# First loads of a cross-network kernel: fewer and larger transfers, two products ahead of the weight sums, far tiles ahead of half of w1

## The chip, the cores and the metric

One core of a Trainium2 chip runs the whole program. The metric is device time in microseconds (us), the median of three runs. The kernel before takes 518.87 us (518.22 to 518.98).

## The reference

Three layers of a compressed interaction network over x of 512 samples, 32 fields and 32 values. Each layer multiplies every hidden row with every field and contracts the products with a weight matrix:

```python
for i, (W, b) in enumerate(zip(Ws, bs)):
    O = W.shape[0]
    H = h.shape[1]
    z = jnp.einsum('bhd,bmd,ohm->bod', h, x, W.reshape(O, H, F))
    z = jax.nn.relu(z + b[None, :, None])
    if i < n_layers - 1:
        half = O // 2
        h, direct = (z[:, :half, :], z[:, half:, :])
    else:
        direct = z
    directs.append(direct)
out = jnp.concatenate(directs, axis=1)
return jnp.sum(out, axis=-1)
```

W0 is 128 by 32*32, W1 is 128 by 64*32, W2 is 1 by 64*32. The output is 512 by 129. Everything is float32.

## The kernel before, in words

The 512 * 32 columns of (sample, value) are cut into 32 chunks of 512 columns, and two chunks make a pair. For a chunk, the partitions hold 32 fields four times over, each copy rotated differently. So one VectorE product of a tile of fields with a tile of repeated rows makes 128 products of two fields per column, and a TensorE matmul against 128 rows of weights contracts them. Four such tiles make a granule. A chunk has five granules: (i, 0) is layer 0 of chunk i + 1, and (i, 1) to (i, 4) are layer 1 of chunk i. Granules 1 and 3 of a chunk read the near tiles `xn`, granules 2 and 4 the far tiles `xf`; granules 1 and 2 read the first copy of layer 0's output, `h1[:, 0]`, and 3 and 4 the second, `h1[:, 1]`.

A float32 matmul is two rows of the trace. To save TensorE time, some tiles of a granule (`SPLIT`, three or two of four) are instead split: ScalarE writes the rounded part `hi` (`make_hi`, L573), GpSimd the remainder `lo` (L563), and three matmuls of single rows (L288, L289, L300) take the place of the whole one (L283). The weights are split the same way at the start (`w0_hi`, `w1_hi` by ScalarE, `w1_lo` by GpSimd, L557).

ScalarE also drains the accumulators: `leave_hidden0(i, 0)` (L602, two instructions) and `leave_hidden0(i, 1)` (L607, four) write the two copies of layer 0's hidden rows with bias b0 into `h1`.

The first two chunks are special. Their layer 0 is the `opening`: four products of field with field, one at a time (L435), each contracted whole (L326), then a small stack product (L475, L328). W0 comes from memory as two tables, straight and mirrored, and VectorE adds them (`sum_w0`, L424). Between the opening's matmuls TensorE runs `IDLE_PRODUCTS`, matmuls of zeros whose result nobody reads (L319).

Every engine's order is written out by hand, with semaphores between the engines. All loads are issued by SyncE, in the order of its code, on one queue: the first near tiles and W0 in interleaved pieces, the first pair's stack operand `xp`, chunk 1's near tiles, b0, w1 in two halves, chunk 0's far tiles, b1, w2, b2, and then the ring of near and far tiles, each after the granule that frees its place. ScalarE's order in chunk 0 is: `w0_hi`, `leave_hidden0(0, 0)`, `w1_hi` of the first half, `leave_hidden0(0, 1)`, `make_hi(0, 1)`, `w1_hi` of the second half, `make_hi(0, 2)`, and on.

Of the kernel before, what the change touches and what calls it, by code (L numbers as in the profile page):

```python
# [11 lines left out]
P = 128  # L12
FIELDS = 32
# [11 lines left out]
T0 = GROUP + 2  # L25
# [6 lines left out]
XF_RING = 2  # L32


GRANULES = 5
RING = 5

# [10 lines left out]
U_AFTER = 3  # L48


IDLE_PRODUCTS = ((10, 2, 4, 0), (0, 3, 0, 0))


def dve_split(i, j):
# [14 lines left out]
    return 1 + GRANULES * i + j if i >= 0 else 0  # L69


def cin_kernel(nc, x_near, x_far, x_pair, x_cols, w0, b0, w1, b1, w2, b2, ident, pick_b, out):
    chunks = x_near.shape[0] // P
    last = chunks - 1
    pairs = chunks // 2
# [15 lines left out]
    with ExitStack() as ctx:  # L91
# [7 lines left out]
            return ctx.enter_context(nc.semaphore(name))  # L99


        w0s = sb("w0s", [P, T0, 2, P])
        w0a = w0s[:, :, 0, :]
        w1s = sb("w1s", [P, T1, P])
        w0_hi = sb("w0_hi", [P, T0, P], F32R)
        w0_lo = sb("w0_lo", [P, SPLIT[0], P], F32R)
        w1_hi = sb("w1_hi", [P, T1, P], F32R)
        w1_lo = sb("w1_lo", [P, T1, P], F32R)
        w2s = sb("w2s", [P, 2 * FIELDS])
        b0s = sb("b0s", [P, 1])  # L110
        b1s = sb("b1s", [P, 1])
        b2s = sb("b2s", [P, 1])
        idents = sb("idents", [P, P])
        pick_bs = sb("pick_bs", [P, 4])

        xn = sb("xn", [P, XN_RING, NEAR_TILES, CHUNK])

# [29 lines left out]
        prod_d = psum("prod_d", [P, CHUNK])  # L147

        zeros_ready = sem("zeros_ready")
        w0_loaded = [sem(f"w0_loaded{part}") for part in range(3)]  # L150
        w1_loaded = [sem(f"w1_loaded{half}") for half in range(2)]
        b0_loaded = sem("b0_loaded")
        small_loaded = sem("small_loaded")
        final_loaded = sem("final_loaded")
        opening_loaded = [sem(f"opening_loaded{part}") for part in range(3)]
        opening_ready = sem("opening_ready")
        xn_loaded = [sem(f"xn_loaded{place}") for place in range(XN_RING)]
        xf_loaded = [sem(f"xf_loaded{place}") for place in range(XF_RING)]
# [41 lines left out]
        @block.sync  # L200
        def _(sp):
            def load_near(i):
                sp.dma_start(xn[:, i % XN_RING, :, :].rearrange("p t c -> p (t c)"),
                             x_near[i * P:(i + 1) * P, :]).then_inc(xn_loaded[i % XN_RING], 16)

            def load_far(i):
                sp.dma_start(xf[:, i % XF_RING, :, :].rearrange("p t c -> p (t c)"),
                             x_far[i * P:(i + 1) * P, :]).then_inc(xf_loaded[i % XF_RING], 16)

            def load_xt(p):  # L210
                cols = slice(p * BLOCKS * FIELDS, (p + 1) * BLOCKS * FIELDS)
                sp.dma_start(xt[:, p % 2, :], x_cols[:, cols]).then_inc(xt_loaded[p % 2], 16)

            def load_w1(half):
                some = slice(half * T1 // 2, (half + 1) * T1 // 2)
                sp.dma_start(w1s[:, some, :], w1[:, some, :]).then_inc(w1_loaded[half], 16)

            def load_near_part(i, first, stop, loaded):
                sp.dma_start(xn[:, i, first:stop, :].rearrange("p t c -> p (t c)"),  # L219
                             x_near[i * P:(i + 1) * P, first * CHUNK:stop * CHUNK]).then_inc(loaded, 16)  # L220

            def load_w0(part, some):
                sp.dma_start(w0s[:, some, :, :].rearrange("p t k o -> p (t k o)"),  # L223
                             w0[:, 2 * P * some.start:2 * P * some.stop]).then_inc(w0_loaded[part], 16)

            def load_pair(p, rows):
                sp.dma_start(xp[rows, :, :].rearrange("p t c -> p (t c)"),
                             x_pair[p * STACKED + rows.start:p * STACKED + rows.stop, :]).then_inc(xp_loaded, 16)


            load_near_part(0, 0, NEAR + 1, opening_loaded[0])
            load_w0(0, slice(0, 1))
            load_near_part(0, NEAR + 1, NEAR + 2, opening_loaded[1])
            load_w0(1, slice(1, 3))
            load_near_part(0, NEAR + 2, NEAR_TILES, xn_loaded[0])
            load_w0(2, slice(3, T0))
            load_pair(0, slice(0, FIELDS))
            load_near_part(1, 0, NEAR + 1, opening_loaded[2])
            load_near_part(1, NEAR + 1, NEAR_TILES, xn_loaded[1])
            sp.dma_start(b0s[:, :], b0).then_inc(b0_loaded, 16)  # L240
            load_w1(0)
            load_w1(1)
            load_far(0)
            sp.dma_start(b1s[:, :], b1).then_inc(small_loaded, 16)
            sp.dma_start(w2s[:, :], w2).then_inc(small_loaded, 16)
            sp.dma_start(b2s[:, :], b2).then_inc(small_loaded, 16)
            load_near(2)
            load_far(1)
            sp.wait_ge(stack_prod_ready, 1)
            load_pair(1, slice(0, STACKED))  # L250
            load_xt(0)
            load_xt(1)
            sp.dma_start(idents[:, :], ident).then_inc(final_loaded, 16)
            sp.dma_start(pick_bs[:, :], pick_b).then_inc(final_loaded, 16)
            for i in range(chunks):
                if i + XN_RING <= last:
                    sp.wait_ge(prod_ready, number(i, 3) + 1)
                    if i:
                        sp.wait_ge(prod_d_ready, dve_number(i, 3))
                    load_near(i + XN_RING)  # L260
                if i + XF_RING <= last:
                    sp.wait_ge(prod_ready, number(i, 4) + 1)
                    load_far(i + XF_RING)
                if i % 2 and (i + 3) // 2 < pairs:
                    sp.wait_ge(stack_prod_ready, (i + 3) // 2)
                    load_pair((i + 3) // 2, slice(0, STACKED))
                if i % 2 and 3 <= i and (i - 3) // 2 + 2 < pairs:
                    p = (i - 3) // 2
                    sp.wait_ge(v_ready, p + 1)
                    load_xt(p + 2)  # L270
            sp.wait_ge(res_ready, 3)
            sp.dma_start(out.rearrange("(q r) c -> q r c", r=4), res[:, :, :]).then_inc(stored, 16)
            sp.wait_ge(stored, 16)

        @block.tensor
        def _(pe):
# [38 lines left out]
            def opening(i, acc):  # L315

                for t in range(GROUP):
                    for _ in range(IDLE_PRODUCTS[i][t]):
                        pe.matmul(prod_d[:, 0:P], v[:, 0:P], v[:, 0:P], start=True, stop=True)  # L319
                    if i == 0:  # L320
                        pe.wait_ge(w0_summed, (t + 1) // 2 + 1)
                    if t < GROUP - 1:
                        pe.wait_ge(opening_ready, (GROUP - 1) * i + t + 1)
                    else:
                        pe.wait_ge(prod_ready, i + 1)
                    pe.matmul(acc[:, :], w0a[:, t, :], prod[:, i, t, :], start=t == 0, stop=False)  # L326
                pe.wait_ge(stack_prod_ready, 1)
                pe.matmul(acc[:, :], w0a[0:FIELDS, GROUP + i, :], first_stack[:, :], start=False,  # L328
                          stop=True).then_inc(granule_done, 1)
# [23 lines left out]
            for i in range(chunks):  # L353
# [18 lines left out]
                for j in range(1, GRANULES):  # L372
# [9 lines left out]
                    if i == last and j == 2:  # L382

                        pe.wait_ge(h1_ready, 6 * chunks)
                        pe.wait_ge(direct0_ready, chunks)
                        pe.wait_ge(final_loaded, 32)
                        turn(0, pairs)
            pe.wait_ge(v_ready, pairs - 1)
            layer2(pairs - 1)
# [5 lines left out]
        def _(dve):  # L395
# [30 lines left out]
            def opening(i):  # L426

                for t in range(GROUP):
                    if t == 0:
                        dve.wait_ge(opening_loaded[2 * i], 16)  # L430
                    elif i == 0 and t == 1:
                        dve.wait_ge(opening_loaded[1], 16)
                    else:
                        dve.wait_ge(xn_loaded[i], 16)
                    dve.tensor_tensor(prod[:, i, t, :], xn[:, i, NEAR + t, :], xn[:, i, X4, :],  # L435
                                      ALU.mult).then_inc(opening_ready if t < GROUP - 1 else prod_ready, 1)
                    if i == 0 and t == 0:
                        sum_w0(1, slice(1, 3))
                    if i == 0 and t == 2:
                        sum_w0(2, slice(3, T0))  # L440

            def make_stack_product(p):

# [25 lines left out]
                                  v[:, :].rearrange("p (a c m) -> p a c m", c=2, m=FIELDS), AX_X, ALU.add).then_inc(z2_summed, 1)  # L469

            dve.memset(v[:, 0:P], 0.0).then_inc(zeros_ready, 1)
            sum_w0(0, slice(0, 1))
# [94 lines left out]
        def _(act):  # L567
# [62 lines left out]
                               bias=b1s[HALF:P, :]).then_inc(direct1_ready, 1)  # L630

            def leave1(i):
                if i == 0:
                    act.wait_ge(small_loaded, 16 * 3)
                leave_hidden1(i, acc1[i % 2])
                leave_direct1(i, acc1[i % 2])

# [13 lines left out]
            act.wait_ge(w0_summed, 3)  # L651
            act.activation(w0_hi[:, :, :], w0a[:, :, :], ACT.Copy).then_inc(w_hi_ready, 1)
            act.wait_ge(b0_loaded, 16)
            leave_hidden0(0, 0)
            for i in range(chunks):
                if i == 0:
# [117 lines left out]
```

## Time and profile before

| | |
|---|---|
| median of three runs | 518.87 us (518.22 to 518.98) |
| the profiled execution's own time | 518.28 us |
| its span, first to last instruction | 516.5 us |
| busy: TensorE, GpSimd, ScalarE, VectorE | 507.9, 480.6, 457.4, 454.6 us |
| granted TensorE clock, mean | 0.999 of full speed |
| moved by DMA | 86.18 MB in 15436 packets |

The span is the time from the first instruction to the last of the profiled execution; 1.78 us of its own time lie around the span. Times in the trace count from the span's start. "Idle before" is an engine's idle time just ahead of an instruction, with what ended it. A wait for several semaphores is put down to the one that came last by the profile.

### The profile page before, as it was taken

The page shows a single profiled execution, that of the slowest core. Times are in us where ns is not written, and L with a number is a line of the kernel's source. Part 1 is how long each engine was busy: PE and PEld are TensorE (multiplying, and loading weights), DVE is VectorE, ACT ScalarE, POOL GpSimd, SP SyncE. Part 2 cuts the span into 40 slices and gives each one's busy share as a digit, 9 for nine tenths or more (in the row PEclk, how much of TensorE's full clock was granted, in tenths as well). Part 3 has the DMA queues.
Part 4 walks back from the last instruction along what each step waited for, and adds up shares of the span by engine and source line. Part 5 has one row for each costly group of instructions (what it writes and reads, how often), then busy time and mean ns, then how long its engine had stood idle before and what let it go on. Part 6 is the DMA issues. An engine that isn't in the chain of part 4 may idle for free.

```text
span 516.5 us, 5766 instructions
## 1 busy us (share of the span) xinstructions
PE 507.9 (98%) x1959; PEld 357.8 (69%) x1959; DVE 454.6 (88%) x379; ACT 457.4 (89%) x574; POOL 480.6 (93%) x167
## 2 busy tenths in 40 slices
PE   8999999999999999999999999999999999999996
PEld 5456776777777777777777777777777777677774
DVE  4999898989989899898989989899898989989782
ACT  1899999999999999999899998989989898998871
POOL 1599999999999999999999999999999999999982
PEclk9999999999999999999999999999999999999999
DMA  8955464343645424464443546424364442542000
GB/s 293 380 198 204 184 225 180 118 153 140 225 183 213 152 109 168 175 225 183 163 147 111 212 183 225 173 111 145 162 225 183 187 151 99 195 183 91 1 0 20
DMA packets 15436, 86.18 MB, mean 167 GB/s; under 512 B 2416, under 2 KB 4720, under 8 KB 7472
## 3 DMA queue, kind: packets, MB, share of 16 engines
q1 hardware_dynamic: 15408, 85.83, 45.2%
q8 instruction: 15, 0.25, 0.2%
q14 instruction: 13, 0.11, 0.1%
HBM read 85.56 MB, written 0.26 MB: 166 GB/s over the span
## 4 chain that ended last, share of the span: by engine, by line
PE 89%; DVE 3%; DMA 2%; issue 2%; ACT 1%; SPq 1%; DVEq 0%; ACTq 0%
PE acc L283 25%; PE acc L289 18%; PE acc L288 17%; PE acc L300 17%; PE acc L294 3%; PE acc L293 3%; PE acc L296 3%; PE u L337 3%; DVE prod L400 3%; DMA xf<-in_x_far 2%; PE acc L366 1%; ACT h L607 1%; SPq L219 0%; ACT hi L573 0%; SPq L223 0%
## 5 line engine op out<-in xcount | busy, mean ns | idle before, releaser
L563 POOL TENSOR_TENSOR lo<-prod,hi 128x1536 fp32r<-128x1536 f32 (+2 forms) x158 | 474.3, 3041 | 11.2 <-ACT hi L573 10.4
L288 PE MATMUL acc<-hi,w_hi 128*128 128x512 f32 x407 | 223.1, 548 | 0.0
L573 ACT ACTIVATE hi<-prod 128x1536 fp32r<-128x1536 f32 (+2 forms) x158 | 202.7, 1298 | 12.5 <-DVE prod L400 11.6
L289 PE MATMUL acc<-hi,w_lo 128*128 128x512 f32 x407 | 160.6, 394 | 0.0
L400 DVE TENSOR_TENSOR prod<-xf,h 128x2048 f32<-128x2048 f32 x64 | 146.1, 2283 | 1.6 <-ACT h L607 1.1
L283 PE MATMUL acc<-prod,w1s 128*128 128x512 f32 x266 | 135.8, 596 | 0.4 <-issue 0.4
L400 DVE TENSOR_TENSOR prod<-xn,h 128x1536 f32<-128x1536 f32 (+1 forms) x64 | 113.0, 1766 | 18.9 <-ACT h L607 16.7
L300 PE MATMUL acc<-lo,w_hi 128*128 128x512 f32 x407 | 120.0, 394 | 0.7 <-POOL lo L563 0.7
L288 PEld LDWEIGHTS acc<-hi,w_hi 128*128 128x128 f32 x407 | 76.7, 188 | 48.5 <-issue 33.8
L289 PEld LDWEIGHTS acc<-hi,w_lo 128*128 128x128 f32 x407 | 76.7, 188 | 48.4 <-issue 37.6
L300 PEld LDWEIGHTS acc<-lo,w_hi 128*128 128x128 f32 x407 | 76.7, 189 | 19.8 <-POOL lo L563 1.1
L607 ACT ACTIVATE h<-acc,b0s 32x512 f32<-32x512 f32 x124 | 79.9, 644 | 3.1
L400 DVE TENSOR_TENSOR prod<-xn,shared 128x2048 f32<-128x2048 f32 x30 | 68.3, 2278 | 0.0
L414 DVE TENSOR_TENSOR lo_d<-prod_d,hi_d 128x512 fp32r<-128x512 f32 x62 | 42.6, 687 | 21.1 <-ACT hi_d L578 21.1
L283 PEld LDWEIGHTS acc<-prod,w1s 128*128 128x128 f32 x266 | 48.9, 189 | 13.8 <-issue 4.4
L602 ACT ACTIVATE h<-acc,b0s 64x512 f32<-64x512 f32 x62 | 40.1, 647 | 16.3 <-PE acc L366 13.1
L408 DVE TENSOR_TENSOR prod_d<-xn,h 128x512 f32<-128x512 f32 x62 | 42.7, 689 | 0.0
L578 ACT ACTIVATE hi_d<-prod_d 128x512 fp32r<-128x512 f32 x62 | 36.8, 593 | 1.1
L283 PE MATMUL acc<-prod,w0s 128*128 128x512 f32 x60 | 30.7, 594 | 1.0 <-ACT h L607 1.0
L623 ACT ACTIVATE h<-acc,b1s 64x512 f32<-64x512 f32 (+1 forms) x33 | 21.8, 663 | 5.9 <-PE acc L300 5.6
L294 PE MATMUL acc<-hi_d,w_lo 128*128 128x512 f32 x62 | 25.0, 403 | 0.0
L293 PE MATMUL acc<-hi_d,w_hi 128*128 128x512 f32 x62 | 24.5, 396 | 0.0
(55 smaller groups left out, 311.4 us busy)
## 6 DMA issues: line engine op xcount, KB each, us to landing
xn<-in_x_near SPq DMA_DIRECT2D x30, 1280.0 KB, 5.4
xf<-in_x_far SPq DMA_DIRECT2D x32, 1024.0 KB, 6.6
xp<-in_x_pair SPq DMA_DIRECT2D x15, 384.0 KB, 7.6
xt<-in_x_cols SPq DMA_DIRECT2D x16, 128.0 KB, 7.5
xn<-in_x_near SPq DMA_DIRECT2D x3, 512.0 KB, 5.9
w1s<-in_w SPq DMA_DIRECT2D x2, 512.0 KB, 9.4
xn<-in_x_near SPq DMA_DIRECT2D x1, 768.0 KB, 9.2
w0s<-in_w SPq DMA_DIRECT2D x1, 384.0 KB, 6.9
```

What stands on the lines that cost most here:

```text
L283: mm = pe.matmul(acc[:, :], w[t], prod[:, place, t, :], start=closes[0] and t == parts, stop=closes[1] and not parts and t == GROUP - 1)
L288: pe.matmul(acc[:, :], w_hi[t], hi[:, place, t, :], start=False, stop=False)
L289: pe.matmul(acc[:, :], w_lo[t], hi[:, place, t, :], start=False, stop=False)
L294: pe.matmul(acc[:, :], w_lo[whole], hi_d[:, at, :], start=False, stop=False)
L300: mm = pe.matmul(acc[:, :], w_hi[t], lo[:, place, t, :], start=False, stop=closes[1] and t == parts - 1)
L400: dve.tensor_tensor(prod[:, n % RING, 0:whole, :], fields[:, 0:whole, :], by.unsqueeze(1).broadcast_to([P, whole, CHUNK]), ALU.mult).then_ ...
L408: dve.tensor_tensor(prod_d[:, :], fields[:, GROUP - 1, :], by, ALU.mult).then_inc(prod_d_ready, 1)
L414: dve.tensor_tensor(lo_d[:, dve_place(j), :], prod_d[:, :], hi_d[:, dve_place(j), :].bitcast(F32), ALU.subtract).then_inc(lo_d_ready, 1)
L563: pool.tensor_tensor(lo[:, place, some, :], prod[:, place, some, :], hi[:, place, some, :].bitcast(F32), ALU.subtract).then_inc(lo_ready, 1)
L573: act.activation(hi[:, n % RING, some, :], prod[:, n % RING, some, :], ACT.Copy).then_inc(hi_ready, 1)
L602: act.activation(h1[half * HALF:(half + 1) * HALF, 0, :], acc[0:HALF, :], ACT.Relu, bias=b0s[0:HALF, :]).then_inc(h1_ready, 1)
L607: act.activation(h1[q * FIELDS:(q + 1) * FIELDS, 1, :], acc[of, :], ACT.Relu, bias=b0s[of, :]).then_inc(h1_ready, 1)
```

## The change

The first loads are fewer and larger. b0, b1, b2, w2 and pick_b are columns of the array w0 (7 + 64 = 71 more columns, so a row has 1607 numbers in place of 1536) and arrive with it. W0 comes in two pieces in place of three, chunk 0's near tiles in two in place of three. VectorE makes two products ahead of the sums of W0. The far tiles of chunk 0 are loaded ahead of w1's second half. The idle products are placed differently.

```diff
-IDLE_PRODUCTS = ((10, 2, 4, 0), (0, 3, 0, 0))
+IDLE_PRODUCTS = ((13, 0, 2, 0), (0, 2, 0, 0))
...
-        w0s = sb("w0s", [P, T0, 2, P])
+        w0_small = sb("w0_small", [P, 2 * P * T0 + SMALL])
+        w0s = w0_small[:, 0:2 * P * T0].rearrange("p (t k o) -> p t k o", k=2, o=P)
         w0a = w0s[:, :, 0, :]
+        small = w0_small[:, 2 * P * T0:]
+        b0s, b1s, b2s = (small[:, k:k + 1] for k in range(3))
+        w2s = small[:, 3:3 + 2 * FIELDS]
+        pick_bs = small[:, 3 + 2 * FIELDS:]
...
-            load_near_part(0, 0, NEAR + 1, opening_loaded[0])
-            load_w0(0, slice(0, 1))
-            load_near_part(0, NEAR + 1, NEAR + 2, opening_loaded[1])
-            load_w0(1, slice(1, 3))
+            load_near_part(0, 0, NEAR + 2, opening_loaded[0])
+            load_w0(0, 0, 2 * P * 2)
+            load_w0(1, 2 * P * 2, 2 * P * T0 + SMALL)
             load_near_part(0, NEAR + 2, NEAR_TILES, xn_loaded[0])
-            load_w0(2, slice(3, T0))
             load_pair(0, slice(0, FIELDS))
-            load_near_part(1, 0, NEAR + 1, opening_loaded[2])
+            load_near_part(1, 0, NEAR + 1, opening_loaded[1])
             load_near_part(1, NEAR + 1, NEAR_TILES, xn_loaded[1])
-            sp.dma_start(b0s[:, :], b0).then_inc(b0_loaded, 16)
             load_w1(0)
+            load_far(0)
             load_w1(1)
-            load_far(0)
-            sp.dma_start(b1s[:, :], b1).then_inc(small_loaded, 16)
-            sp.dma_start(w2s[:, :], w2).then_inc(small_loaded, 16)
-            sp.dma_start(b2s[:, :], b2).then_inc(small_loaded, 16)
             load_near(2)
...
                 for t in range(GROUP):
-                    if t == 0:
-                        dve.wait_ge(opening_loaded[2 * i], 16)
-                    elif i == 0 and t == 1:
-                        dve.wait_ge(opening_loaded[1], 16)
+                    if t < 2 - i:
+                        dve.wait_ge(opening_loaded[i], 16)
                     else:
                         dve.wait_ge(xn_loaded[i], 16)
                     dve.tensor_tensor(prod[:, i, t, :], xn[:, i, NEAR + t, :], xn[:, i, X4, :],
                                       ALU.mult).then_inc(opening_ready if t < GROUP - 1 else prod_ready, 1)
-                    if i == 0 and t == 0:
-                        sum_w0(1, slice(1, 3))
-                    if i == 0 and t == 2:
-                        sum_w0(2, slice(3, T0))
+                    if i == 0 and t == 1:
+                        sum_w0(0, slice(0, 2))
+                        sum_w0(1, slice(2, T0))
...
-            act.wait_ge(b0_loaded, 16)
             leave_hidden0(0, 0)
```

The next two pieces show SyncE's queue, from the first load to the last before it first waits, before and then in the change. `in_w` is the array that is loaded, w0, w1 or w2; `w_small` is the tile that holds W0 and the small inputs.

```order
L219 DMA xn<-in_x_near 128x1024
L223 DMA w0s<-in_w 128x256
L219 DMA xn<-in_x_near 128x512
L223 DMA w0s<-in_w 128x512
L219 DMA xn<-in_x_near 128x1024
L223 DMA w0s<-in_w 128x768
L227 DMA xp<-in_x_pair 32x1024
L219 DMA xn<-in_x_near 128x1024
L219 DMA xn<-in_x_near 128x1536
L240 DMA b0s<-in_b 128x1
L216 DMA w1s<-in_w 128x1024 x2
L207 DMA xf<-in_x_far 128x2048
```

```order
L220 DMA xn<-in_x_near 128x1536
L224 DMA w_small<-in_w 128x512
L224 DMA w_small<-in_w 128x1095
L220 DMA xn<-in_x_near 128x1024
L227 DMA xp<-in_x_pair 32x1024
L220 DMA xn<-in_x_near 128x1024
L220 DMA xn<-in_x_near 128x1536
L217 DMA w1s<-in_w 128x1024
L208 DMA xf<-in_x_far 128x2048
L217 DMA w1s<-in_w 128x1024
```

The far tiles move from thirteenth place to ninth, and one half of w1 moves behind them. VectorE's opening, before and then in the change:

```order
L424 TENSOR_TENSOR w0s<-w0s 128x128 [waits w0_loaded0]
L435 TENSOR_TENSOR prod<-xn 128x512 [waits opening_loaded0]
L424 TENSOR_TENSOR w0s<-w0s 128x2x128 [waits w0_loaded1]
L435 TENSOR_TENSOR prod<-xn 128x512 [waits opening_loaded1]
L435 TENSOR_TENSOR prod<-xn 128x512 [waits xn_loaded0]
L424 TENSOR_TENSOR w0s<-w0s 128x3x128 [waits w0_loaded2]
L435 TENSOR_TENSOR prod<-xn 128x512 [waits xn_loaded0]
L475 TENSOR_TENSOR h<-xp 32x512 [waits xp_loaded]
```

```order
L426 TENSOR_TENSOR prod<-xn 128x512 [waits opening_loaded0] x2
L417 TENSOR_TENSOR w_small<-w_small 128x2x128 [waits w0_loaded0]
L417 TENSOR_TENSOR w_small<-w_small 128x4x128 [waits w0_loaded1]
L426 TENSOR_TENSOR prod<-xn 128x512 [waits xn_loaded0] x2
L464 TENSOR_TENSOR h<-xp 32x512 [waits xp_loaded]
```

Before, the fourth product stands behind a sum that waits for W0's last piece. In the change both sums stand ahead of the third product, and the third and fourth stand behind the near tiles' last piece alone.

## Rows read from the trace of the kernel before

**Rows 1.** Windows: us, busy PE, PEld, DVE, ACT, POOL, then clock, DMA share, GB/s

```profile
100.00:200.00 100.00, 100.00 (x389) 71.30 (x388) 92.42 (x78) 93.82 (x117) 98.71 (x34) 1.00 0.50 185
```

**Rows 2.** Timeline, 20 to 50 us: start, us, engine, line, instruction, [idle before <-releaser]

```profile
27.81 1.49 ACT L573 ACTIVATE hi<-prod 128x1536 fp32r<-128x1536 f32 x1 [0.89 <-DVE prod L400]
...
45.21 1.06 ACT L573 ACTIVATE hi<-prod 128x1024 fp32r<-128x1024 f32 x1 [0.17 <-DVE prod L400]
...
49.63 1.13 PE L283 MATMUL acc<-prod,w0s 128*128 128x512 f32 x2 [1.03 <-ACT h L607]
```

**Rows 3.** The chain of waits, 0 to 50 us: start, us, what

```profile
7.05 11.75 DMA xf<-in_x_far
...
18.89 2.30 DVE prod L400
```

**Rows 4.** Timeline, 0 to 14 us: the opening's last pieces on VectorE

```profile
10.01 0.56 DVE L424 TENSOR_TENSOR w0s<-w0s 128x384 f32<-128x384 f32 x1 [0.79 <-DMA w0s<-in_w]
...
10.49 0.68 DVE L435 TENSOR_TENSOR prod<-xn 128x512 f32<-128x512 f32 x1
...
11.09 0.67 DVE L475 TENSOR_TENSOR h<-xp 32x512 f32<-32x512 f32 x1
```

**Rows 5.** Timeline, 13.5 to 45 us: VectorE and ScalarE from the opening into layer 1

```profile
12.93 2.63 DVE L435 TENSOR_TENSOR prod<-xn 128x512 f32<-128x512 f32 x4
...
15.48 2.28 DVE L400 TENSOR_TENSOR prod<-xn,h 128x2048 f32<-128x2048 f32 x1
...
16.16 2.65 ACT L607 ACTIVATE h<-acc,b0s 32x512 f32<-32x512 f32 x4
...
18.89 2.29 DVE L400 TENSOR_TENSOR prod<-xf,h 128x2048 f32<-128x2048 f32 x1 [1.14 <-ACT h L607]
...
19.27 1.04 ACT L649 ACTIVATE w_hi<-w1s 128x1024 fp32r<-128x1024 f32 x1
...
21.10 2.28 DVE L400 TENSOR_TENSOR prod<-xn,h 128x2048 f32<-128x2048 f32 x1
21.21 1.06 ACT L573 ACTIVATE hi<-prod 128x1024 fp32r<-128x1024 f32 x1 [0.90 <-DVE prod L400]
```

**Rows 6.** DMA issues in windows of under 1 us: line, KB each, us to landing

```profile
xn<-in_x_near SPq DMA_DIRECT2D x1, 256.0 KB, 3.8
...
w0s<-in_w SPq DMA_DIRECT2D x1, 256.0 KB, 5.1
...
xn<-in_x_near SPq DMA_DIRECT2D x1, 512.0 KB, 5.9
...
w0s<-in_w SPq DMA_DIRECT2D x1, 384.0 KB, 6.9
```

**Rows 7.** Timeline of SyncE: when those four loads are issued

```profile
1.65 0.42 SPq L219 DMA_DIRECT2D xn<-in_x_near  x1
2.11 0.43 SPq L223 DMA_DIRECT2D w0s<-in_w  x1
2.59 0.43 SPq L219 DMA_DIRECT2D xn<-in_x_near  x1
3.06 0.43 SPq L223 DMA_DIRECT2D w0s<-in_w  x1
```

**Rows 8.** Timeline, 0 to 14 us: the opening on TensorE and ScalarE

```profile
5.97 1.53 PE L326 MATMUL acc<-prod,w0s 128*128 128x512 f32 x2 [0.28 <-DVE prod L435]
...
12.35 1.12 PE L328 MATMUL acc<-h,w0s 32*128 32x512 f32 x2
...
13.83 0.65 ACT L602 ACTIVATE h<-acc,b0s 64x512 f32<-64x512 f32 x1 [2.38 <-DMA b0s<-in_b]
```

**Rows 9.** Timeline, 500 to 516.5 us: the last matmul

```profile
513.07 0.39 PE L392 MATMUL shared<-pick_bs,v 128*128 128x4 f32 x2 [0.73 <-DVE v L542]
```

**Rows 10.** Windows behind it, columns as in rows 1

```profile
514.00:515.00 1.00, 0.00 (x0) 0.00 (x0) 0.00 (x0) 0.00 (x0) 0.00 (x0) 1.00 0.44 175
515.00:516.00 1.00, 0.00 (x0) 0.00 (x0) 0.00 (x0) 0.00 (x0) 0.00 (x0) 0.72 0.23 89
```

More of the change, by code:

```diff
@@ L32 @@
 XF_RING = 2
+SMALL = 3 + 2 * FIELDS + 4
 GRANULES = 5
@@ L69, in granule, with cin_kernel @@
     return 1 + GRANULES * i + j if i >= 0 else 0
-def cin_kernel(nc, x_near, x_far, x_pair, x_cols, w0, b0, w1, b1, w2, b2, ident, pick_b, out):
+def cin_kernel(nc, x_near, x_far, x_pair, x_cols, w0, w1, ident, out):
     chunks = x_near.shape[0] // P
@@ L108, in cin_kernel @@
         w1_lo = sb("w1_lo", [P, T1, P], F32R)
[L109 to L112, printed above, removed]
         idents = sb("idents", [P, P])
-        pick_bs = sb("pick_bs", [P, 4])
         xn = sb("xn", [P, XN_RING, NEAR_TILES, CHUNK])
@@ L149, in cin_kernel @@
         zeros_ready = sem("zeros_ready")
-        w0_loaded = [sem(f"w0_loaded{part}") for part in range(3)]
+        w0_loaded = [sem(f"w0_loaded{part}") for part in range(2)]
         w1_loaded = [sem(f"w1_loaded{half}") for half in range(2)]
-        b0_loaded = sem("b0_loaded")
-        small_loaded = sem("small_loaded")
         final_loaded = sem("final_loaded")
-        opening_loaded = [sem(f"opening_loaded{part}") for part in range(3)]
+        opening_loaded = [sem(f"opening_loaded{part}") for part in range(2)]
         opening_ready = sem("opening_ready")
@@ L220, in load_near_part, with load_w0 @@
                              x_near[i * P:(i + 1) * P, first * CHUNK:stop * CHUNK]).then_inc(loaded, 16)
-            def load_w0(part, some):
-                sp.dma_start(w0s[:, some, :, :].rearrange("p t k o -> p (t k o)"),
-                             w0[:, 2 * P * some.start:2 * P * some.stop]).then_inc(w0_loaded[part], 16)
+            def load_w0(part, first, stop):
+                sp.dma_start(w0_small[:, first:stop], w0[:, first:stop]).then_inc(w0_loaded[part], 16)
             def load_pair(p, rows):
@@ L253, in _ @@
             sp.dma_start(idents[:, :], ident).then_inc(final_loaded, 16)
-            sp.dma_start(pick_bs[:, :], pick_b).then_inc(final_loaded, 16)
             for i in range(chunks):
@@ L320, in opening @@
                     if i == 0:
-                        pe.wait_ge(w0_summed, (t + 1) // 2 + 1)
+                        pe.wait_ge(w0_summed, t // 2 + 1)
                     if t < GROUP - 1:
@@ L385, in _ @@
                         pe.wait_ge(direct0_ready, chunks)
-                        pe.wait_ge(final_loaded, 32)
+                        pe.wait_ge(final_loaded, 16)
                         turn(0, pairs)
@@ L471, in _ @@
             dve.memset(v[:, 0:P], 0.0).then_inc(zeros_ready, 1)
-            sum_w0(0, slice(0, 1))
             opening(0)
@@ L632, in leave1 @@
             def leave1(i):
-                if i == 0:
-                    act.wait_ge(small_loaded, 16 * 3)
                 leave_hidden1(i, acc1[i % 2])
@@ L649, in w1_hi_half @@
                 act.activation(w1_hi[:, some, :], w1s[:, some, :], ACT.Copy).then_inc(w_hi_ready, 1)
-            act.wait_ge(w0_summed, 3)
+            act.wait_ge(w0_summed, 2)
             act.activation(w0_hi[:, :, :], w0a[:, :, :], ACT.Copy).then_inc(w_hi_ready, 1)
-            act.wait_ge(b0_loaded, 16)
             leave_hidden0(0, 0)
@@ L759 @@
     pick_b = np.repeat(np.eye(4, dtype=np.float32), d, axis=0)
+    b2 = np.broadcast_to(np.asarray(L0_rec_b2).reshape(1, 1), (P, 1))
+    w0 = np.concatenate([np.stack([straight, mirrored], axis=2).reshape(P, -1), np.asarray(L0_rec_b0).reshape(P, 1),
+                         np.asarray(L0_rec_b1).reshape(P, 1), b2, w2.reshape(P, 2 * fields), pick_b], axis=1)
     arrays = {
-        "x_near": x_near, "x_far": x_far, "x_pair": x_pair, "x_cols": x_cols, "w0": np.ascontiguousarray(np.stack([straight, mirrored], axis=2)).reshape(P, -1),
-        "b0": np.asarray(L0_rec_b0).reshape(P, 1), "w1": w1, "b1": np.asarray(L0_rec_b1).reshape(P, 1),
-        "w2": w2.reshape(P, 2 * fields), "b2": np.ascontiguousarray(np.broadcast_to(np.asarray(L0_rec_b2).reshape(1, 1), (P, 1))),
-        "ident": ident, "pick_b": pick_b,
+        "x_near": x_near, "x_far": x_far, "x_pair": x_pair, "x_cols": x_cols, "w0": np.ascontiguousarray(w0), "w1": w1,
+        "ident": ident,
     }
```

## The prediction

> **What bounds the kernel now.** I read the windows first. In the steady part TensorE is busy all 100 us of 100, GpSimd 98.7, the others less [rows 1]: TensorE sets the pace, and the change touches none of its work there. So the end moves only if the moment moves from which TensorE never waits again. The timeline gives that moment: at 49.63 us TensorE has stood idle for 1.03 us and starts behind ScalarE's drain of layer 0 [rows 2]. After it no wait of TensorE on another engine is left until the last chunk. Then I followed the chain of waits back from there. It goes over ScalarE, released at 45.21 by a VectorE product [rows 2], and over VectorE and ScalarE by turns down to the product of granule (0, 2), which starts at 18.89, and to the load of chunk 0's far tiles, issued at 7.05 and landed 11.75 us later, at 18.80 [rows 3]. That is what bounds the start: VectorE ended granule (0, 1) at 17.76 and sat idle 1.14 us [rows 5]. The page puts this idle time down to ScalarE's drain (16.16 to 18.81), but (0, 2) reads the first copy of the hidden rows, drained earlier; the drain and the load ended 0.01 us apart, and the load is the one that (0, 2) needs.
>
> The rule for the sum: each us by which (0, 2) starts earlier reaches 49.63, and so the end, unless another engine on the way lacks slack. TensorE has its own slack of 1.03 us there.
>
> **The far tiles' move, in bytes.** A row of the order gives 4 bytes a number, so the queue up to W0's last piece holds 512 + 128 + 256 + 256 + 512 + 384 = 2048 KB, landed at 3.06 + 6.9 = 9.96 [rows 6, 7]. Up to the far tiles it is 5504.5 KB, landed at 18.80. The stretch between runs at 3456.5 / 8.84 = 391 KB/us. In the change the far tiles have 512 KB of w1 and b0 no longer ahead of them, and 35.5 KB of small columns more: 5027.5 KB in all. At that rate they land 477 / 391 = 1.22 us earlier, at 17.58. Issuing is not what delays them: they wait nearly 12 us in the queue, and a load's issue takes 0.43 [rows 7]. So the six loads that are gone save nothing by their number as such; what counts is their place and their rate.
>
> **The opening.** VectorE runs without a gap from 10.01, when it begins the last sum of W0, to 17.76 [rows 4, 5]. Now it waits for the near tiles' last piece instead, ahead of the third product; call the product's start S. From the fourth product's start to (0, 1) it is 15.48 - 10.49 = 4.99 us before and after [rows 4, 5]. Ahead of it stands one product more, 0.65 (four take 2.63, the last 0.68) [rows 5]. Granule (0, 1) takes 21.10 - 18.89 = 2.21 as any of them. So VectorE can start (0, 2) at S + 7.85. The two sums lie ahead of S, under the load. The sum of W0's four tiles would take 0.69, one step of 0.13 more than the 0.56 of three.
>
> When is S? The near tiles' last piece has 2083.5 KB up to its end, 35.5 more than the 2048 that landed at 9.96: at 391 KB/us that is 10.05. But the first loads ran below that rate. The loads landed at 1.65 + 3.8 = 5.45, 7.21, 8.49 and 9.96 [rows 6, 7], so 256 KB of W0 took 1.76 us (145 KB/us), 512 KB of near tiles 1.28 (400), 384 KB of W0 1.47 (261). The first 768 KB would land at 5.45 - 128 / 391 = 5.12. Bound from below: all the rest at 391, 5.12 + 1315.5 / 391 = 8.48. Bound from above: each kind at its own rate, 5.12 + 1.76 + 547.5 / 261 + 1.28 = 10.26. I take 9.8, the 10.05 by bytes less 0.25 for four loads with longer rows in place of six; nearer to the upper end, since that end and the 10.05 rest on the same kinds of load. With 0.05 for the start, S = 9.85, and VectorE is ready for (0, 2) at 17.70. The far tiles gain the same 0.25 and land at 17.33. So they are no longer late; VectorE's own chain is. **(0, 2) starts 18.89 - 17.70 = 1.19 us earlier.**
>
> The Trainium skill, page "DMA: Bandwidth & Descriptors", section "How a descriptor splits into AXI transactions", speaks against the merged rows: a descriptor that starts off a 256-byte boundary also fetches the bytes below its start. W0's rows are now 6428 bytes apart. Worked out from the page as an estimate, up to 8 beats more on the 137 of a 4380-byte row, 6% of 547.5 KB; the gain would be about 0.1 us smaller. No row of before has such a load.
>
> **What lies beside it.** b0's load held ScalarE's first drain until 13.83, while TensorE ended the stack matmul at 12.35 + 1.12 = 13.47 [rows 8]. b0 now comes with W0. TensorE takes the third product at 10.6 and has three matmuls to the end of the stack product, 1.12 at most each [rows 8], so by 14.0 at the latest; their ends overlap, and I take 13.6. The two drains of 0.65 run from 13.7 to 15.0. VectorE wants it at 15.49. Worth nothing by itself, since 0.5 us of slack covers it. ScalarE then goes on without a gap: w1's first half, four drains, `make_hi(0, 1)`, w1's second half. It began the last of these 5.44 us after the drains' start (19.27 - 13.83), so it begins that near 19.1 and ends near 20.2. The second half lands at 18.80 + 35 / 391 - 0.25 = 18.6, in time by half a us. `make_hi(0, 2)` starts at 20.2 in place of 21.21 [rows 5], 1.0 earlier, 0.2 short of VectorE's gain; the 0.89 us that ScalarE idles ahead of 27.81 [rows 2] takes that up. GpSimd's stream hangs on that `make_hi` and moves by 1.0; TensorE's slack covers the rest. One idle product less in chunk 1 shortens TensorE's own work by less than a matmul there, nothing on the path.
>
> **The sum.** The profiled execution took 518.28 us, 516.5 of them span. 518.28 - 1.19 = 517.09. The median of before stands 0.59 above the profiled execution, so I forecast 517.09 + 0.59 = 517.68, say **517.7 us**. About 0.2%, 1.04 us, is what a measurement of this kernel tells from no change; the forecast lies just beyond it.
>
> **Rivals.**
>
> *The first loads run at full rate.* S is then 8.53 and (0, 2) at 16.38, behind the far tiles' 16.01. Gain 2.51, 516.4 us. For it: six loads become four, and later ones of the same kinds ran at 391 KB/us. Against it: near tiles reached 400 in the opening too, only W0 did not, and W0 is still there. Chance 0.12.
>
> *The wait goes to w1's second half on ScalarE.* It is now last of the three and holds `make_hi(0, 2)` and all that follows it in ScalarE's order. It decides from a landing of 19.1. If it lands at 20.3, its 1.04 us push `make_hi(0, 2)` to 21.4, 0.2 later than before; with the 0.89 of idle time ScalarE is 0.7 early at 27.81, and that is all that passes: 518.2. For it: only half a us of slack. Against it: its bytes end where the far tiles' ended, at 18.9 without any gain of rate. Chance 0.20, with all other ways in which the gain is cut to under 0.7 on the way.
>
> *W0's merged rows are slow, and the opening starts late: slower.* At the slowest rate of rows 6 and 7 for all of W0, 803.5 / 145 = 5.54 us, the near tiles' last piece lands at 5.12 + 5.54 + 1.28 = 11.94, and (0, 2) starts at 11.99 + 7.85 = 19.84, 0.95 later than before: 519.8. It decides from S = 11.04. For it: W0 was slow twice. Against it: the second time, with longer rows, it was nearly twice as fast. Chance 0.07.
>
> *TensorE's clock falls in the opening: slower.* No idle product now stands between the second matmul and the last two; W0's first piece would land near 5.12 + 1.76 = 6.9 and be summed by 7.4; two matmuls of 1.12 bring TensorE to 9.6, and after two idle products it waits for the third product, until 10.6: up to 1 us of idleness. Near the start a matmul of two rows took 1.53 us against 1.12 later [rows 8], so each slow row costs 0.41. Six of them up to the stack matmul make the first drain end at 15.0 + 2.5 = 17.5, and (0, 2) starts near 19.7: 519.7. Against it: after the last matmul (ended 513.46) the granted clock was still 1.00 up to 515 and fell only in the next us [rows 9, 10]. Chance 0.04. The Trainium skill, page "TensorE: Matmul & The Clock Gate", section "Part 1: The HAM clock gate", calls the slow clock the default, which activity releases; the end of this trace, 0.72 behind the last matmul, agrees.
>
> **How the numbers follow.** My forecast, a gain of 0.7 to 1.9 us around 1.19, has 0.57, the rivals 0.12, 0.20, 0.07 and 0.04. The range of 516.6 to 519.0 leaves out most of the two slow cases and the far end of the fast one, some 0.15. Faster by over 0.2% (under 517.83) are the fast rival and 0.43 of the forecast's 0.57: 0.55. Slower by over 0.2% (over 519.91) is what lies beyond the prices of the two slow rivals, 0.06. The rest, 0.39, is within 0.2%.
>
> **What would show it.** Right: the third product (now L426) starts at 9.5 to 10.2; the far product of (0, 2) near 17.7 with no idle time ahead of it; the far tiles land before it; w1's second half rounds at 19.1 without waiting for its load; TensorE's last early wait on ScalarE ends near 48.4. Wrong: the third product after 11.04; a wait for w1 ahead of `make_hi(0, 2)`; matmuls of 1.5 us after 9.6; or TensorE without its wait near 49, which would mean that something else held it there.

## The result, and the profile after

The changed kernel takes 515.33 us (515.27 to 515.41), the kernel before 518.67 in the same comparison: a ratio of 0.9936, 95% interval 0.9919 to 0.9954. That is 3.3 us less. The forecast was 517.7, 1.19 less than the 518.87 it started from, and its range ended at 516.6. The profiled execution took 515.27 us with a span of 513.5.

The start first. The four engines in the timeline, 8 to 18 us, of the changed kernel (start, us, engine, line, instruction, idle before):

```profile
8.86 0.99 POOL L538 TENSOR_TENSOR w_lo<-w_small,w_hi 128x384 fp32r<-128x384 f32 x1 [8.42 <-ACT w_hi L639]
9.00 2.00 DVE L426 TENSOR_TENSOR prod<-xn 128x512 f32<-128x512 f32 x2 [1.09 <-DMA xn<-in_x_near]
...
10.55 1.96 PE L319 MATMUL acc<-prod,w_small 128*128 128x512 f32 x4 [1.23 <-DVE prod L426]
...
11.63 0.41 DVE L468 TENSOR_TENSOR w_hi<-w_small,w_hi 32x256 fp32r<-32x256 f32 x1
...
13.59 1.33 ACT L591 ACTIVATE h<-acc,w_small 64x512 f32<-64x512 f32 x2 [4.81 <-PE acc L321]
...
14.95 2.29 DVE L393 TENSOR_TENSOR prod<-xn,h 128x2048 f32<-128x2048 f32 x1 [0.38 <-ACT h L591]
...
17.15 2.28 DVE L393 TENSOR_TENSOR prod<-xf,h 128x2048 f32<-128x2048 f32 x1
```

The third product starts at 9.00 in place of the forecast 9.85. It and the fourth take 2.00 us; the first and second, from 5.21 on, take 1.29. Granule (0, 2) starts at 17.15 with no idle time ahead of it, 1.74 us earlier than before [rows 5]; 1.19 was forecast. The chain of waits, 0 to 50 us, of the same kernel:

```profile
2.11 6.87 DMA xn<-in_x_near
...
9.00 1.41 DVE prod L426
...
10.55 1.96 PE acc L319 x4
...
47.88 1.13 PE acc L276 x2
```

The far tiles are gone from it. It now begins with the near tiles' last piece and runs over TensorE and ScalarE's drains. TensorE's last early wait ends at 47.88, 1.75 us earlier than the 49.63 of before [rows 2], so the whole gain of the start arrives there. But the span is 3.0 us shorter. The other 1.25 us come later, where TensorE never waits. The stack matmul, one a chunk, shows it. In the timeline of TensorE, its second and its last, first of the kernel before:

```profile
52.69 0.40 PE L366 MATMUL acc<-stack,w_hi 96*128 96x512 f32 x1
484.44 0.39 PE L366 MATMUL acc<-stack,w_hi 96*128 96x512 f32 x1
```

and of the changed one:

```profile
50.93 0.40 PE L359 MATMUL acc<-stack,w_hi 96*128 96x512 f32 x1
481.58 0.40 PE L359 MATMUL acc<-stack,w_hi 96*128 96x512 f32 x1
```

Between them lie 14 pairs of chunks: 431.75 / 14 = 30.84 us a pair before, 430.65 / 14 = 30.76 after. TensorE does the same instructions, without a wait, in 1.10 us less. I call this number, the distance of those two rows over 14, **the pace**. Groups by line and form, 100 to 480 us, say which instructions; the kernel before:

```profile
L283 PE MATMUL acc<-prod,w1s 128*128 128x512 f32 x200 | 102.8, 595 | 0.0
...
L294 PE MATMUL acc<-hi_d,w_lo 128*128 128x512 f32 x50 | 20.2, 404 | 0.0
L293 PE MATMUL acc<-hi_d,w_hi 128*128 128x512 f32 x50 | 19.8, 396 | 0.0
L296 PE MATMUL acc<-lo_d,w_hi 128*128 128x512 f32 x50 | 19.8, 395 | 0.0
```

and the changed kernel:

```profile
L276 PE MATMUL acc<-prod,w1s 128*128 128x512 f32 x198 | 101.7, 595 | 0.0
L287 PE MATMUL acc<-hi_d,w_lo 128*128 128x512 f32 x50 | 19.7, 394 | 0.0
L289 PE MATMUL acc<-lo_d,w_hi 128*128 128x512 f32 x50 | 19.5, 389 | 0.0
L286 PE MATMUL acc<-hi_d,w_hi 128*128 128x512 f32 x49 | 19.2, 391 | 0.0
```

Whole matmuls, two rows each, keep their 595 ns. The single-row matmuls of these three groups are 5 to 10 ns shorter; the three larger groups, on `hi` and `lo`, move by 1 or 2 ns, not all the same way (L288 548 to 550, L289 395 to 393, L300 393 to 392). What the change did to them is in the tile list: the space of five small inputs shrank from 384 to 288 bytes, and it lies behind W0 and in front of all other weights now, so every tile behind W0 moved.

### The profile page after: what moved, and what is told of

Its sections match the earlier page's. It is cut to its first block, busy times and chain, and to the rows that moved or that the text cites. A ratio compares the mean times of both kernels' runs of the same rounds, so it can differ in the third digit from the quotient of the medians.

```text
span 513.5 us, 5748 instructions
## 1 busy us (share of the span) xinstructions
PE 505.1 (98%) x1955; PEld 356.4 (69%) x1955; DVE 454.3 (88%) x378; ACT 457.6 (89%) x574; POOL 480.2 (94%) x167
## 4 chain that ended last, share of the span: by engine, by line
PE 90%; DVE 3%; ACT 3%; issue 1%; DMA 1%; SPq 0%; DVEq 0%; ACTq 0%
PE acc L276 25%; PE acc L281 18%; PE acc L282 18%; PE acc L293 17%; PE acc L287 3%; PE acc L286 3%; PE u L330 3%; PE acc L289 3%; DVE prod L393 2%; DMA xn<-in_x_near 1%; PE acc L359 1%; ACT h L596 1%; ACT hi L562 0%; PE acc L319 0%; ACT w_hi L636 0%
## 5 line engine op out<-in xcount | busy, mean ns | idle before, releaser
L596 ACT ACTIVATE h<-acc,w_small 32x512 f32<-32x512 f32 x124 | 79.9, 644 | 3.2
L591 ACT ACTIVATE h<-acc,w_small 64x512 f32<-64x512 f32 x62 | 40.1, 646 | 15.9 <-PE acc L359 10.3
L276 PE MATMUL acc<-prod,w_small 128*128 128x512 f32 x60 | 30.7, 593 | 0.6 <-ACT h L596 0.6
L612 ACT ACTIVATE h<-acc,w_small 64x512 f32<-64x512 f32 (+1 forms) x33 | 21.7, 662 | 5.9 <-PE acc L293 5.5
```

The source lines that it names most:

```text
L276: mm = pe.matmul(acc[:, :], w[t], prod[:, place, t, :], start=closes[0] and t == parts, stop=closes[1] and not parts and t == GROUP - 1)
L591: act.activation(h1[half * HALF:(half + 1) * HALF, 0, :], acc[0:HALF, :], ACT.Relu, bias=b0s[0:HALF, :]).then_inc(h1_ready, 1)
L596: act.activation(h1[q * FIELDS:(q + 1) * FIELDS, 1, :], acc[of, :], ACT.Relu, bias=b0s[of, :]).then_inc(h1_ready, 1)
```

## The experiments

The theory after the result: 1.75 us from the start, by the far tiles' place and by the loads, and 1.1 us from the places of tiles. A ratio is given to the kernel before, measured beside each run.

**Which part of the places? e1 and e2.** e1 is the kernel before with

```diff
-        b0s = sb("b0s", [P, 1])
-        b1s = sb("b1s", [P, 1])
-        b2s = sb("b2s", [P, 1])
-        pick_bs = sb("pick_bs", [P, 4])
+        tiny = sb("tiny", [P, 7])
+        b0s, b1s, b2s = (tiny[:, k:k + 1] for k in range(3))
+        pick_bs = tiny[:, 3:7]
```

> The kernel before, with b0, b1, b2 and pick_b as columns of one tile, so that every tile from xn on lies 96 bytes lower, as in the changed kernel; loads and order untouched. Addresses theory (matmuls that read tiles at the lower addresses take a few ns less, the weights' places don't matter): the stack matmuls of the steady part stand 30.76 us apart by pairs of chunks in place of 30.84, the start of layer 1 at 49.63 does not move, and the time falls by 1.1 to 1.3 us, to 517.4. Rival one (the steady gain comes from the start, through another phase between the engines): no change, 518.7. Rival two (it comes from where the weights lie, which don't move here): no change either, and the matmuls on hi_d keep their 404 ns.

Measured: 518.91 us, ratio 1.0004 (0.9995 to 1.0013), pace 30.85. Nothing gained: the lower tiles alone are not it. Two rivals stood, phase and the weights' places. e2 is the changed kernel with `pad = sb("pad", [P, 24])` behind `idents`.

> The changed kernel with an unused tile of 96 bytes a partition behind idents, so that xn and all behind it lie where they lay before; the weights stay moved. Addresses theory: pairs of chunks 30.84 us apart again, start of layer 1 at 47.88 as in the changed kernel, time up by 1.1 to 1.3 us to 516.5. Rivals one and two (phase, weights' places): 515.3, unchanged.

Measured: 519.45 us, ratio 1.0014 (1.0005 to 1.0023): 4 us lost by an unused tile of 96 bytes, three times what I expected. (0, 2) starts at 17.31, as good as in the changed kernel. The loss is in the pace:

```profile
51.10 0.40 PE L360 MATMUL acc<-stack,w_hi 96*128 96x512 f32 x1
485.65 0.40 PE L360 MATMUL acc<-stack,w_hi 96*128 96x512 f32 x1
```

434.55 / 14 = 31.04 us a pair. So places matter, but not by the simple rule that I had.

**The far tiles' place alone. e3 and e4.** e3 is the kernel before with `load_far(0)` ahead of `load_w1(1)`; e4 the changed kernel with the two in the old order.

> The kernel before with the far tiles of chunk 0 loaded ahead of w1's second half, nothing else. Theory (the far tiles' landing alone bounds granule (0, 2)): they land near 17.5, (0, 2) starts at VectorE's 17.7, 1.2 us earlier, and the end comes 1.1 to 1.2 us earlier, 517.5. Rival (ScalarE's rounding of w1's second half takes over): less than 0.7 us, with a wait for w1 ahead of the rounding.

Measured: 517.52 us, ratio 0.9977 (0.9969 to 0.9986), 1.25 us less than the 518.77 beside it. (0, 2) starts at 17.79 behind (0, 1) without idle time:

```profile
15.60 2.28 DVE L400 TENSOR_TENSOR prod<-xn,h 128x2048 f32<-128x2048 f32 x1
17.79 2.28 DVE L400 TENSOR_TENSOR prod<-xf,h 128x2048 f32<-128x2048 f32 x1
```

> The changed kernel with w1's second half ahead of the far tiles, as before. Theory: the far tiles land 1.2 us later, near 17.5, so (0, 2) starts near 17.55 in place of 17.15 and the end comes 0.4 us later, 515.7: in the changed kernel the order of the two loads is worth only 0.4. Rival (the order is most of the gain): 1.2 us later, 516.5.

Measured: 515.97 us, ratio 0.9945 (0.9933 to 0.9957). The far tiles are late again, and (0, 2) waits for them, from 17.3 to 17.91:

```profile
17.91 2.29 DVE L393 TENSOR_TENSOR prod<-xf,h 128x2048 f32<-128x2048 f32 x1 [0.60 <-DMA xf<-in_x_far]
```

That is 0.5 to 0.6 us against the changed kernel, near the 0.4 expected. The order of the two loads is worth 1.2 us where the opening is as it was, and half that in the changed kernel, whose other loads land earlier.

**Is the pace drawn anew? e5 to e8.** e5 is the changed kernel again; e6, e7 and e8 have the padding of e2 with 32, 64 and 512 bytes.

> The changed kernel again, not an instruction changed. Addresses theory (what e1 and e2 left of it: the starts of single-row matmuls depend on where weights and moving tiles lie together): pairs of chunks 30.76 us apart again, 515.3. Rival (the pace is drawn anew with each load of a program or each start, and 515.3 was a lucky draw): another period, up to 31.04, and up to 519.

> The changed kernel with 32 unused bytes a partition behind idents (xn at 52672 in place of 52640). Addresses theory by parity of 64 bytes (in the changed kernel weights and moving tiles all begin 32 bytes off a multiple of 64; with 96 bytes of padding the moving tiles alone began on one): as with 96 bytes, pairs 31.04 us apart, 519.4. Addresses theory without that parity: some third value. Rival (drawn anew): no order among the runs.

> The changed kernel with 64 unused bytes behind idents. Addresses theory by parity of 64 bytes: unchanged, 30.76 us a pair, 515.3. Without that parity, or drawn anew: some other value between 515.3 and 519.5.

> The changed kernel with 512 unused bytes behind idents. Addresses theory by any parity up to 512 bytes: unchanged, 515.3. Drawn anew: another value.

Measured: 515.45, 517.09, 514.37 and 515.39 us; ratios 0.9937 (0.9925 to 0.9950), 0.9970 (0.9959 to 0.9982), 0.9915 (0.9902 to 0.9929) and 0.9938 (0.9925 to 0.9950); pace 30.76, 30.88, 30.68 and 30.76. The pace is no draw: it repeats to 0.003 us in e5 and with 512 bytes. The parity of 64 bytes is wrong too: 32 bytes gave another value than 96, and 64 bytes gave a faster kernel than the changed one.

**Whose place? e9, e10, e13.** e9 is the kernel before with a tile of 64 bytes behind `pick_bs`. e10 is the kernel before with the small inputs in w0's rows, and nothing else of the change. e13 is the changed kernel with 96 unused bytes in front of `w0_small`, so that all its tiles move together.

> The kernel before with 64 unused bytes a partition behind pick_b's tile, nothing else: xn and all behind it 64 bytes higher. So far the pace went by how the tiles from xn on lie against the weights, in bytes over a multiple of 128: 0 gave 30.84 and 30.76 us a pair of chunks, 32 gave 30.85 and 30.88, 64 gave 30.68, 96 gave 31.04. Theory (the distance of the two decides): about 30.7 us a pair, start unchanged at 49.63, time down by 1.5 to 2.3 us, near 516.8. Rival (the tiles' own place decides, 96 over a multiple of 128 being best): a place of 64 gave 30.88 in the changed kernel with 32 bytes of padding, so up by 0.5, near 519.2.

Measured: 520.35 us, ratio 1.0034 (1.0021 to 1.0046), pace 30.94: neither value. The distance over a multiple of 128 does not decide, the tiles' own place over 128 does not either.

> The kernel before with b0, b1, b2, w2 and pick_b as columns of w0, loaded with W0's last piece; all other loads and all orders as before. Its tiles lie exactly as the changed kernel's. Theory: the far tiles still bound granule (0, 2), which starts at most 0.2 us earlier; the steady part takes the changed kernel's 30.76 us a pair, which is worth 1.1; in all 517.4. Rival (the small loads held up the queue): (0, 2) a further 0.5 to 1 us earlier, 516.6.

Measured: 517.44 us, ratio 0.9975 (0.9966 to 0.9984), 1.14 less than the 518.58 beside it, pace 30.76. The stack matmul's rows:

```profile
53.07 0.40 PE L359 MATMUL acc<-stack,w_hi 96*128 96x512 f32 x1
483.73 0.40 PE L359 MATMUL acc<-stack,w_hi 96*128 96x512 f32 x1
```

The old order of loads has the changed kernel's pace as soon as its tiles lie alike. In its profile (0, 2) starts at 19.29, no earlier than before. So the small loads did not hold up the queue.

> The changed kernel with 96 unused bytes a partition in front of W0's tile, so that every tile of it begins on a multiple of 128, as in the kernel before. Theory (the pace is set by where weights and moving tiles begin over a multiple of 128, both of them): the pace of the kernel before, 30.84 us a pair of chunks, so 1.1 us later at the end, 516.4, and the start as in the changed kernel. Rival (only the distance between the two groups counts, and 64 bytes misled for another reason): 30.76 and 515.3. A third value would say that 128 is not the period, or that other tiles' places count.

Measured: 515.47 us, ratio 0.9940 (0.9926 to 0.9953), pace 30.76. Here the rival of the expectation won: with weights and tiles from `xn` on at multiples of 128, as before, the pace stays the changed kernel's. All tiles moved together by 96 bytes make no difference, so the distance between the two groups is what counts, and its period is more than 128 bytes.

**The period. e16 to e18**, each e12 (below) with another padding.

> e12 with 128 bytes of padding in place of 64. Distance from w1_hi to xn, over a multiple of 512: 128. Seen so far at 0, 32, 64, 96, 288, 384, 448: 30.761, 30.880, 30.682, 31.040, 30.853, 30.840, 30.937 us a pair. Theory (the distance decides, with a period of 256 bytes): as at 384, 30.84, so 0.16 a pair or 2.4 us slower than e12, 516.1. Rival (the period is 512, nothing smaller): some other value.

> e12 with 192 bytes of padding. Theory (period 256): as at 448, 30.94 us a pair, 3.8 us slower than e12, 517.6. Rival (period 512): some other value.

> e12 with 256 bytes of padding. Theory (period 256): as at 0, 30.76 us a pair, 1.2 us slower than e12, 515.0. Rival (period 512): some other value, and a place that is faster than 64 may be among these three.

Measured: 516.38, 517.62 and 514.95 us (ratios 0.9951, 0.9977, 0.9924), pace 30.84, 30.93 and 30.76: the three values that a period of 256 bytes foretold, and the times within 0.3 us. All kernels by the distance from `w1_hi` to `xn`, taken from the built programs:

| bytes over a multiple of 256 | pace, us a pair | kernels |
|---|---|---|
| 0 | 30.76 | changed, e4, e5, e8, e10, e13, e14, e15, e18 |
| 32 | 30.85, 30.88 | e1; e6 |
| 64 | 30.68, 30.67, 30.68 | e7, e11, e12 |
| 96 | 31.04 | e2 |
| 128 | 30.84, 30.85, 30.84 | before, e3, e16 |
| 192 | 30.94, 30.93 | e9, e17 |

Distances of 160 and 224 bytes were not tried.

**Why was the third product slow? e11, e12.** e11 is e7 with `pool.wait_ge(stack_prod_ready, 1)` ahead of GpSimd's `w0_lo`. In e12, e7 too, GpSimd does not make it at all:

```diff
+            act.activation(w0_hi[:, 0:SPLIT[0], :], w0a[:, 0:SPLIT[0], :], ACT.Copy).then_inc(w0_hi_first, 1)
+            act.activation(w0_hi[:, SPLIT[0]:, :], w0a[:, SPLIT[0]:, :], ACT.Copy).then_inc(w_hi_ready, 1)
...
                         sum_w0(1, slice(2, T0))
+                        dve.wait_ge(w0_hi_first, 1)
+                        dve.tensor_tensor(w0_lo[:, :, :], w0a[:, 0:SPLIT[0], :], w0_hi[:, 0:SPLIT[0], :].bitcast(F32),
+                                          ALU.subtract).then_inc(w0_lo_ready, 1)
```

> The changed kernel with 64 bytes of padding, and GpSimd's w0_lo held until the stack product is made. Theory (VectorE's third product took 1.40 us in place of 0.68 because GpSimd made w0_lo meanwhile, as the 1.10 us of the weight subtraction did before): the third product takes 0.68, another VectorE instruction takes 0.7 more, the first drain starts 0.6 earlier, (0, 2) starts 0.3 to 0.4 us earlier, 514.0. Rival (the third product was slow because its load was still landing): it stays at 1.4 us, 514.4 as without the hold.

Measured: 513.83 us, ratio 0.9910 (0.9896 to 0.9923). In the timeline the two products take 1.29 us, and the product that now lies beside GpSimd's subtraction takes 1.37 in place of 0.68. From the third product's start to (0, 2) it is 7.67 us, against 8.00 in e7, so 0.33 less, as expected; the third product itself started 0.14 later, so (0, 2), at 17.02, is only 0.19 ahead of e7's 17.21:

```profile
9.35 1.29 DVE L427 TENSOR_TENSOR prod<-xn 128x512 f32<-128x512 f32 x2 [1.37 <-DMA xn<-in_x_near]
...
11.38 1.15 POOL L540 TENSOR_TENSOR w_lo<-w_small,w_hi 128x384 fp32r<-128x384 f32 x1 [10.94 <-DVE h L465]
11.71 1.37 DVE L427 TENSOR_TENSOR prod<-xn 128x512 f32<-128x512 f32 x1
```

> The changed kernel with 64 bytes of padding; ScalarE rounds W0 in two pieces and VectorE makes w0_lo itself in its idle time ahead of the third product, so that GpSimd does nothing there. Theory: no VectorE instruction is held, third product near 9.1, first drain near 13.0, (0, 1) near 14.35, and (0, 2) near 16.5, just behind the far tiles' landing at 16.3: 0.65 us earlier than with the padding alone, 513.7. Rival (w1's rounding on ScalarE bounds make_hi(0, 2) now): 0.3 us or less, 514.1.

Measured: 513.80 us, ratio 0.9907 (0.9894 to 0.9921). (0, 2) starts at 16.70, 0.5 us ahead of e7, and the pace is the same; the medians are 0.57 apart, near the 0.65 expected. No VectorE instruction is held any more. What is left there is a wait of 0.55 us, up to 12.69, for chunk 1's near tiles.

**The order, and the pieces. e14, e15.** e14 puts the first sum of W0 between the first two products. e15 is e10 with the far tiles first.

> The changed kernel with the first sum of W0 between the first two products in place of behind both. Theory (the order of products and sums is worth nothing, since TensorE is through with the first two and waits over 1 us for the third): the first matmul starts 0.5 us earlier, the third product and all behind it stay, 515.3. Rival (the order matters): more than 0.3 us either way.

Measured: 515.43 us, ratio 0.9940 (0.9928 to 0.9953). TensorE's first matmul starts at 6.32 in place of 6.89, the third product at 9.04, (0, 2) at 17.14: the order is worth nothing.

> The kernel before with the small inputs in w0's rows and the far tiles ahead of w1's second half, but W0 and the near tiles in three pieces each and the order of sums and products as before. Theory (the far tiles' place and the tiles' addresses are 2.2 of the 3.3 us, the fewer pieces the rest): (0, 2) starts at VectorE's 17.7 to 18.1, the steady pace is 30.76, 516.3. Rival (fewer pieces are worth nothing once the far tiles are early): (0, 2) at 17.2, 515.4.

Measured: 516.24 us, ratio 0.9950 (0.9937 to 0.9962), runs from 514.97 to 516.60. The profiled execution is the fastest of them, with (0, 2) at 16.82, so its rows don't speak for the median. Here a comparison over all profiles helps. Where W0 and the near tiles come in three pieces each (before, e1, e3, e9, e10, e15), VectorE starts W0's last sum at 10.01, 10.41, 10.15, 10.31, 10.60 and 9.15. With two pieces each, in the changed kernel and its thirteen variants, the third product starts between 9.00 and 9.44; it waits for the last piece in ten of them, and in the four with `w0_lo` on VectorE (e12, e16 to e18) it follows that at once, so the piece is there by 9.03 to 9.30. Fewer pieces land earlier, by nearly 1 us against five of the six, and scatter less. The step from e15 to the changed kernel also holds the new order of sums and products, which e14 shows to be worth nothing, and the new places of the idle products, which no run tries alone.

## Why the prediction was wrong

**The step that failed** is the first: "the change touches none of its work there. So the end moves only if the moment moves from which TensorE never waits again." The instructions were the same, but not where their tiles lie. The change took the space of the small tiles away and moved the distance between the weights and the tiles behind them from 128 over a multiple of 256 bytes to 0. That is 0.08 us a pair and 1.1 us in all: e10 shows it without any of the loads' gain, e2 shows it taken away and more. None of the five cases of the forecast held it. It was not the only miss: 515.33 and 1.1 are 516.4, by this estimate still just under the range, so the start was mis-sized as well.

**The mechanism of the start was right, its size too small.** The far tiles bounded (0, 2), and moving them is worth 1.25 us alone (e3), against 1.22 by bytes. It is also right that VectorE's chain, not the load, held (0, 2) afterwards, and that TensorE's slack and ScalarE's idle time let all of it through: 1.74 us at (0, 2), 1.75 at TensorE's last early wait.

**The mis-sized term is S.** I took 9.85, from a landing at 9.8; it was 9.00, and 9.44 at most. I had priced W0 by its own slow rows and kept nearer to the upper bound of 10.26. But the first 768 KB, issued at 0.74, landed 4.4 later, at 5.14, and W0's 803.5 KB by 7.2, where its second sum starts: 390 KB/us, the rate of the later stretch.

```profile
xn<-in_x_near SPq DMA_DIRECT2D x1, 768.0 KB, 4.4
...
w_small<-in_w SPq DMA_DIRECT2D x1, 547.5 KB, 5.5
...
7.21 0.69 DVE L417 TENSOR_TENSOR w_small<-w_small 128x512 f32<-128x512 f32 x1 [0.38 <-DMA w_small<-in_w]
```

So the slowness was not W0's own but went with the three shorter pieces between others; whether their number, their row length or their place made it, no run shows. The rival with slow merged rows is refuted by the same number. The rival at full rate is not borne out either: the near tiles' piece behind W0 landed at 2.11 + 6.87 = 8.98, and 512 KB in 1.8 us are some 280 KB/us, under the 400 of before, so S was 9.00 and not 8.53. The Trainium skill, page "DMA: Bandwidth & Descriptors", section "How a descriptor splits into AXI transactions", counts extra bytes for a row that starts off a 256-byte boundary. The forecast's estimate from it was 0.1 us; the landings above are given to 0.1 us, so the 390 KB/us neither show it nor rule it out.

**Errors inside the chain took back a part of S.** S came 0.85 us earlier than forecast, (0, 2) only 0.55: S + 7.85 is 16.85, and it started at 17.15. In S + 7.85 the 1.10 us of the weight subtraction stood as fixed. It took 0.41 after. GpSimd's w0_lo had held it before, and holds the third product now: 1.40 in place of 0.68 (e11 moves that stall a second time, e12 removes it). Held there, it delays TensorE's third matmul and so the first drain. (0, 1) then waited 0.38 us for ScalarE, where I had counted 0.5 us of slack. The Trainium skill, page "SBUF — State Buffer", section "Who interferes with whom", says that a VectorE `tensor_tensor` with both inputs in SBUF contends with GpSimd's reads, that such contention is an exclusive lock, and that the order of issue decides who blocks. Two rows agree: the third product lasts until 10.40, 0.55 past GpSimd's end at 9.85, where such a product alone takes 0.68, and the product of granule (0, 1), whose `h1` lies in PSUM, keeps its 2.29 us at 14.95 while GpSimd makes w1's remainder from 15.97 on.

**The other two rivals** cost nothing. w1's second half, issued at 5.23, landed 12.3 us later, near 17.5, and its rounding started at 19.03 without a wait. The clock did not fall: TensorE stood idle for 1.23 us ahead of 10.55, the granted clock reads 1.00 in each us from 6 to 15, and the two matmuls behind the wait took 1.96 us together.

**The 0.59 us that the sum adds for the median** did not hold for the changed kernel, whose median is 0.06 above its profiled execution. The profile of before was an early one: (0, 2) starts in it at 18.89, in e1, e9 and e10, with the far tiles in the same place of the queue, at 19.29 to 19.46. So the 2.35 us between 517.68 and 515.33 are 0.55 at (0, 2), 1.27 behind TensorE's last early wait, nearly all of it pace, and 0.53 of this term.

Over the kernels in between, the measured 3.3 us part like this: 518.6 to 517.44 by the tiles' places (e10), to 516.24 by the far tiles (e15), to 515.4 by fewer pieces, with what came along with them. In the other order the last two differ: 517.44 to 515.97 by the pieces (e4), and 0.6 by the far tiles.

## What to carry to other kernels

A change that merges or drops tiles moves all that is allocated behind them, and a kernel bound by short back-to-back matmuls can gain or lose as much by that as by what was meant (here 4.1 us lost by 96 bytes, against 3.3 gained); try padding in steps of 32 bytes over a whole period and keep the best, or hold the places fixed when something else is to be measured. When a load bounds the start, count the bytes ahead of it, and give a range for the rate: here the merged pieces of W0 came at 390 KB/us and the piece behind them at some 280. When an instruction takes far more time in the trace than others of its size, look for what another engine does beside it: here the stall moved with the schedule and was no fixed part of the chain.

The best version found is e12: 513.80 us, ratio 0.9907, against 0.9936 for the change; e11, at 513.83, can't be told from it.

## What the runs showed of the hardware that was not expected

The start-to-start time of single-row matmuls of 512 columns, some 0.23 us with a weight load for each, goes by the distance between tiles modulo 256 bytes, as far as six distances and three repeats of them show: the same program takes 514.37, 515.39, 517.09 or 519.45 us by 64, 512, 32 or 96 bytes of padding. Moving all tiles together by 96 bytes changes nothing (e13). Whole matmuls against w1 keep 594 or 595 ns in all twenty profiles. Those against W0 take 590 to 592 ns at every distance but 64, the fastest place, where they take 602 to 604 (e7, e11, e12); in e7, groups by line and form, 100 to 480 us:

```profile
L277 PE MATMUL acc<-prod,w_small 128*128 128x512 f32 x50 | 26.1, 604 | 0.0
```

Which of the many tiles meet is open: only the distance from the weights and `idents` to all tiles from `xn` on was changed, never a single tile's, and no run tells whether the weights' reads, the moving tiles' or both are what waits. The 32-byte place gave two values, 30.85 and 30.88, on two kernels; that rest is open too.
